# Copying columns of gathered rows in the third and last layer's passes instead of the second and last

**Profile.** How to read it: one execution, slowest core, us unless ns; L and a number is a source line. 1 busy time by engine, 2 the same in 40 slices (tenths; PEclk the granted TensorE clock), 3 DMA queues, 4 the chain that set the end, 5 groups by cost and what they waited for, 6 DMA issues and landing times.

```text
span 11398.7 us, 49869 instructions
## 1 busy us (share of the span) xinstructions
PE 963.7 (8%) x3313; PEld 683.1 (6%) x3313; DVE 7218.8 (63%) x6973; ACT 5405.5 (47%) x6327; POOL 8161.8 (72%) x8602
## 2 busy tenths in 40 slices
PE   4122222221000000030000001100000000000001
PEld 3111111110000000010000000100000000000001
DVE  8845555553888888859999997454544443333334
ACT  6244444442666666546666765333333333333332
POOL 2177777777777777667777776777777767777776
PEclk8555555655555555565555555555555555555555
DMA  8756666663666666646666665333333333333333
GB/s 307 275 193 204 202 207 199 205 201 110 213 212 215 211 216 210 200 147 225 221 225 222 223 224 171 92 110 113 110 113 110 113 96 105 108 108 107 105 108 98
DMA packets 918124, 1946.97 MB, mean 171 GB/s; under 512 B 336914, under 2 KB 552682, under 8 KB 917369
## 3 DMA queue, kind: packets, MB, share of 16 engines
q1 hardware_dynamic: 586976, 1132.18, 28.3%
q0 software_dynamic: 330704, 811.70, 24.2%
q10 hardware_dynamic: 144, 0.41, 0.0%
HBM read 1204.65 MB, written 741.68 MB: 171 GB/s over the span
## 4 chain that ended last, share of the span: by engine, by line
POOL 51%; issue 21%; DVE 13%; ACT 7%; DMA 5%; PE 1%; SPq 1%; POOLq 0%; DVEq 0%; ACTq 0%
POOL region L1413 48%; DVE work L1584 4%; ACT work L1678 3%; DVE psB L1484 3%; DMA region<-x,ix_s 2%; DVE psR L1569 2%; DVE psR L1577 2%; ACT psB L1615 1%; POOL work L1920 1%; DMA region<-start_rows_by_dst 1%; DVE region L686 1%; DVE region L687 1%; SPq L1742 1%; POOL start_rows_by_dst L1166 0%; POOL start_ed L1002 0%
## 5 line engine op out<-in xcount | busy, mean ns | idle before, releaser
L1584 DVE TENSOR_TENSOR_SCAN work<-work,psR 128x1792 f32<-128x1792 f32 (+2 forms) x496 | 1971.2, 3974 | 90.2 <-DVE ix_s L1503 54.6
L1413 POOL DMA_INDIRECT region<-kv,ix_s x1597 | 1511.3, 946 | 512.1 <-issue 480.2
L1413 POOL DMA_INDIRECT region<-qm,ix_s x1612 | 1523.1, 945 | 492.6 <-issue 490.5
L1413 POOL DMA_INDIRECT region<-k,ix_s x1612 | 1521.3, 944 | 491.3 <-issue 491.3
L1413 POOL DMA_INDIRECT region<-h,ix_s x1612 | 1520.8, 943 | 491.3 <-issue 491.3
L1413 POOL DMA_INDIRECT region<-x,ix_s x1597 | 1506.6, 943 | 498.6 <-issue 451.7
L1602 ACT COPY work<-region 128x1664 f32<-128x1664 f32 (+1 forms) x496 | 1162.5, 2344 | 1373.4 <-DMA region<-start_rows_by_dst 831.4
L1484 DVE TENSOR_TENSOR_SCAN psB<-psB,work 128x1792 f32<-128x1792 f32 (+1 forms) x496 | 1485.1, 2994 | 412.9 <-ACT psB L1615 375.9
L1678 ACT COPY work<-work 128x1664 f32<-128x1664 f32 (+2 forms) x496 | 1539.0, 3103 | 0.0
L1677 ACT COPY psR<-work 128x128 f32<-128x128 f32 (+2 forms) x496 | 189.5, 382 | 2441.6 <-DVEq L1585 2115.5
L1514 DVE TENSOR_TENSOR work<-region,psB 128x1664 f32<-128x1664 f32 x372 | 702.0, 1887 | 800.1 <-DMA region<-k,ix_s 528.8
(11 more groups left out here) (343 smaller groups left out, 5066.0 us busy)
## 6 DMA issues: line engine op xcount, KB each, us to landing
region<-start_rows_by_dst SPq DMA_DIRECT2D x248, 832.0 KB
state_p<-work SPq DMA_DIRECT2D x124, 936.0 KB, 4.1
state_p<-work SPq DMA_DIRECT2D x124, 884.0 KB, 3.9
region<-start_rows_by_src SPq DMA_DIRECT2D x124, 832.0 KB
start_rows_by_dst<-zero_t SPq DMA_DIRECT2D x62, 1664.0 KB, 7.7
state_pA<-work SPq DMA_DIRECT2D x124, 832.0 KB, 4.9
state_p<-work SPq DMA_DIRECT2D x124, 832.0 KB, 3.5
start_rows_by_src<-zero_t SPq DMA_DIRECT2D x1, 59904.0 KB, 163.6
```

The lines of the kernel that those rows point to most:

```text
L1413: g_.indirect_dma_start(to[b][:, k, 0:wd_s], None, q.tabs, bass.IndirectOffsetOnAxis(ap=ix_s[b][:, k:k + 1], axis=0))\
L1584: c.do(nc.vector.tensor_tensor_scan(q.st[:, 0:F * (K + 1)], decay_at(q, b)[:, 0:F * (K + 1)], summed[:, 0:F * (K + 1)], 0.0, ALU.mult, ALU ...
```

**Timings so far.**

| what | value |
|---|---|
| time, median of 3 (lowest to highest) | 11399.98 us (11398.78 to 11407.63) |
| the profiled execution: its time, its span | 11400.63 us, 11398.7 us |
| busy in the span: POOL, DVE, ACT, PE | 8161.8, 7218.8, 5405.5, 963.7 us |
| 5200 to 7050 us, inside p1: POOL, DVE, ACT busy, DMA share | 1366.45, 1712.41, 1274.20 us, 0.67 |
| 7250 to 9050 us, inside p2: POOL, DVE, ACT busy, DMA share | 1360.44, 890.23, 685.76 us, 0.36 |
| 9350 to 11250 us, inside p3: POOL, DVE, ACT busy, DMA share | 1436.09, 713.35, 608.37 us, 0.34 |
| line 1413 in the whole span, by table | kv (p1) x1597, qm (pA) x1612, k (pB) x1612, h (p2) x1612, x (p3) x1597 |

**Computes.**

```python
def layer1(node_features, edge_index, edge_features, Wq, bq, Wk, bk, Wv, bv, We, be, Wo, bo):   # the second layer
    sources, targets = edge_index
    q_t, k_s, v_s = q[targets], k[sources], v[sources]          # q, k, v: (6250, 8, 16)
    scores = jnp.sum(q_t * k_s, axis=-1) * scale + (edge_features @ We + be)
    max_s = jax.ops.segment_max(scores, targets, num_segments=n_nodes)
    e = jnp.exp(scores - max_s[targets])
    denom = jax.ops.segment_sum(e, targets, num_segments=n_nodes) + 1e-10
    weighted = ((e / denom[targets])[:, :, None] * v_s).reshape(scores.shape[0], -1)
    return jax.ops.segment_sum(weighted, targets, num_segments=n_nodes) @ Wo + bo

def layer2(x, edge_index, W, a_src, a_dst):                      # the third layer
    h = jnp.einsum('ni,hio->nho', x, W)                          # (6250, 4, 32)
    e = leaky_relu(e_src[src] + e_dst[dst], 0.2)
    exp_e = jnp.exp(e - jnp.maximum(segment_max(e, dst), 0.0)[dst])
    alpha = exp_e / (segment_sum(exp_e, dst)[dst] + EPS)
    return segment_sum(alpha[..., None] * h[src], dst).reshape(num_nodes, -1)

def layer3(x, edge_index, edge_weight, W1, b1, W2, b2):          # the last layer
    agg = segment_sum(edge_weight[:, None] * x[row], col)
    return leaky_relu((agg + x) @ W1.T + b1 + agg * x @ W2.T + b2, 0.2)
```

**Patch.** The table of passes that are copied ahead names p2 instead of p1; 15 columns in each of p2 and p3. A row of p2's table is 132 numbers; its copy reads 144 and so runs on into the next row. Every table gets one row more, which six small DMAs fill with zeros at the start of the program, and SyncE waits for them before the first copy. The rows of the DRAM buffer for copied columns are 288 numbers apart instead of 264.

```diff
-        qm0_t = dram("qm0", [NN * P, 264])
+        qm0_t = dram("qm0", [NN * P + 1, 264])
...
-        kv1_t = dram("kv1", [NN * P, 2 * D])
-        h2_t = dram("h2", [NN * P, D + 4])
+        kv1_t = dram("kv1", [NN * P + 1, 2 * D])
+        h2_t = dram("h2", [NN * P + 1, D + 4])
...
-        x3_t = dram("x3", [NN * P, D])
-        ahead_t = dram("rows_ahead", [OFTEN.cols, P, 264])
+        x3_t = dram("x3", [NN * P + 1, D])
+        ahead_t = dram("rows_ahead", [OFTEN.cols, P, 288])
...
-        AHEAD = {P1: OFTEN, P3: OFTEN}
+        AHEAD = {P2: OFTEN, P3: OFTEN}
+        COPIED = {P2: D + 16, P3: D}
...
+            for t in (qm0_t, kv1_t, h2_t, x3_t):
+                w = t.shape[1]
+                for c in range(0, w, 144):
+                    n = min(144, w - c)
+                    sp.dma_start(t[NN * P:NN * P + 1, c:c + n], ctz[:, 0:n]).then_inc(S("dummy_rows"), 16)
...
-        NDUMMY = 5
+        NDUMMY = 5 + 6
...
-            wd = q.tabs.shape[1]
-            sp.dma_start(ahead_t[j, r:r + 1, 0:wd], q.tabs[bass.ds(number, 1), :]).then_inc(S(f"row_ahead{column_number(q, j) % 2}"), 16)
+            d, wd = q.tabs.shape[1], COPIED[q]
+            row = q.tabs.rearrange("n d -> (n d)")[bass.ds(number * d, wd)].rearrange("(a d) -> a d", a=1)
+            sp.dma_start(ahead_t[j, r:r + 1, 0:wd], row).then_inc(S(f"row_ahead{column_number(q, j) % 2}"), 16)
...
             if q.ahead:
                 sp.wait_ge(S("numbers"), 4)
+                sp.wait_ge(S("dummy_rows"), 16 * NDUMMY)
```

**Predicted.** GpSimd's gathers were taken to bound the third layer's pass, and VectorE with stalls the second's until the copies go. 11400 - 18.7 - 7, with up to 2 back, gave 11375 us, range 11364 to 11392.

**After the run.** New time over old: 0.9975, so close to no change.

The changed kernel takes 11371.68 us, median of 16 runs (11367.31 to 11376.81); the kernel before takes 11400.12 us beside it (16 runs, 11395.57 to 11407.63). That is 28.4 us less, a ratio of 0.9975 with a 95% interval of 0.9967 to 0.9982.

What follows compares the result with a forecast made beforehand.

Steps and rivals of the forecast that it cites:

- 15 gathers less in the third layer's pass: Third layer's pass: GpSimd's back-to-back gathers set the end, so taking out 15 at 1.248 us each removes 18.7 us.
- The late loads: Third layer's pass: loads and stores that the added copies delay on SyncE were claimed to meet idle engines.
- The second layer's pass gets 7 us shorter, not 19 longer: Second layer's pass: without copies GpSimd becomes the limit by a hair, 2018 us against 2025, despite 15 gathers put back.
- The stalls come from SyncE's order and not from memory traffic: Second layer's pass: VectorE stalls because SyncE reads row numbers ahead of the load of starting rows, then issues copies for 11 us.
- The strongest way to the other side: Memory traffic causes VectorE's stalls: second layer's pass pays 18.8 us, third loses a few, end 11404 us; no own chance given.
- The 48 bytes more per copy: Third layer's pass: the longer copies were claimed to move nothing on the path.
- SyncE had room: Third layer's pass: 16 copies take SyncE about 11 us of a half's 16.2 us, so they fit.
- The six small DMAs and the wait: Start of the program: filling the extra table rows with zeros and waiting for it costs under 2 us.

**Why the prediction was right, and one of its steps wrong.**

The sum held: 11375 us was predicted and 11371.68 measured, 28.4 us less than before instead of 25. The main cause is two separate gains, in two passes with different limiters. In the third layer's pass the gathers of GpSimd set the pace, and 15 of 1612 went. In the second layer's pass SyncE's own work for the copies had made the loads of starting rows late and VectorE stall; without it the pass got shorter although GpSimd gathers 15 columns more.

**15 gathers less in the third layer's pass, 18.7 us: right.** With copies added in that pass to the kernel of before, which kept its others, the kernel took 16.7 us less; with the copies in that pass left out of the changed kernel it took 19.3 us more. The late loads met idle engines, as argued: from 7250 to 9180 us ScalarE waited 21.8 us in all for that pass's loads of start values (0.9 before), and VectorE still 688.3 us for gathers, so nothing of it is seen on the path.

```profile
DVE s_max L1538 <- DMA region<-h,ix_s: 688.3, 119, 8.4
...
ACT work L1608 <- DMA region<-start_ed: 21.8, 22, 2.4
```

**The second layer's pass gets 7 us shorter, not 19 longer: right in sign, mis-sized.** With copies in the last layer's pass alone the kernel took 10.6 us less than before (11390.95 against 11401.59), and that pass 11.1 us less. The estimate had 2025 us from the first gather to the last before (1597 at 1.268 us) and 2018 us without the copies (1612 at 1.252 us); measured were 2022.1 us and, in that run, 7021.0 - 5007.0 = 2014.0 us (1.250 us each). Both terms were 3 to 4 us too long, so their difference of 7 came near the measured 8.1 us in part by luck. The other 3 us are the pass's tail, which the estimate left out: the last gather of the pass was followed by the first of the next after 164.2 us before and 161.2 us in that run.

**The stalls come from SyncE's order and not from memory traffic: right.** Moving only the reading of row numbers behind the load of starting rows, with every copy kept, took 12.0 us off the kernel and 11.5 us off that pass. Copying the same number of bytes with one DMA in a half, right behind the load and without the reading, took 15.5 us off the kernel and 15.9 us off the pass, so the copied bytes were not what held the load up. So most of the loss was the 4 us of reading ahead of a load. Some 4 us more seem to go with SyncE's 11 us of copies in a half: that is from one trace of each, and the ranges of the two kernels' times overlap. What share of those 4 us the packets have, which were also fewer in that run, is left open. The strongest way to the other side needed the traffic to be the cause, and falls with it.

**The 48 bytes more per copy (144 numbers in place of the row's 132) move nothing on the path: wrong, and the largest miss.** They take 205 us off, and this step decides whether the change pays: with copies of 132 numbers the same kernel took 11576.83 us. The claim that SyncE had room rested on 11 us for 16 copies, read from the second layer's copies of 256 numbers, and was carried over to the third layer's row as if issue time didn't depend on the row's length. In the lengths measured it goes with how the length divides: 144 and 256 numbers, multiples of 16, take 492 ns of issue, 132 (12 pieces by the packet count) 729 ns, 140 (14 pieces) 761 ns. That a multiple of 64 bytes, or a power of two of pieces, is what counts would fit as well. With 132 numbers sixteen copies take 14.66 us instead of 10.95 us, a pair of halves takes SyncE 35.44 us against the gathers' 32.14 us, and SyncE sets the pace of the pass. The room itself was also smaller than the 5 us in each half that the step gave: the reading of row numbers takes 3.6 us of a pair here too, and with 144 numbers SyncE was idle for 5.0 us in a pair. The forecast came out only because the kernel that was forecast had the 144 and the copies it was read from have 256; by the reasons given, that is luck.

The Trainium skill, in "DMA: Bandwidth & Descriptors", section "Why a DMA increments its semaphore by 16 and not by 1", says that a DMA is split over the largest number up to 16 that divides the slowest dimension longer than 1 of both its sides, and that for one issued from a queue like SyncE's the issuing sequencer itself writes what is missing to 16 on the semaphore. The packets agree with the first part: 25, 29 and 33 for a copy of 132, 140 and 144 numbers, each twice 12, 14 or 16 and one more. The second part would explain why the two copies under 16 pieces take longer to issue than the one with 16; the issue times fit it, but no run here separates that write from the rest of the issue.

**The six small DMAs and the wait, under 2 us: not contradicted.** The first gather of the first pass started at 643.2 us in the changed kernel and at 643.6 us before. That start varies from 643.2 to 648.4 us over the five kernels with these DMAs and from 643.6 to 646.7 us over the three without, so a cost of 2 us can't be told apart.

**What to carry to other kernels.**

A queue that issues in order is an engine with a budget: add up its issues and register reads per turn of the loop, and put the load with the nearest deadline ahead of them. Here 4 us of reading ahead of one load cost 12 us in a pass in which VectorE was busy for 93% of the time, and nothing showed in the pass with idle engines. Before moving many small DMAs, read the issue time from copies of exactly that length, and try a length that divides by 16; rounding 132 numbers up to 144 was worth 205 us. And where two engines run nearly level (here VectorE with 16.19 us a half and the gathers with 16.25 us), work can be moved back to the apparent bottleneck at no cost as long as the other engine's stalls go with it.

**What the runs showed of the hardware.**

- The issue time of a one-row DRAM to DRAM copy from SyncE doesn't grow with its bytes: 492 ns (median) for 128, 144 and 256 numbers, 729 ns for 132 and 761 ns for 140.
- One DMA of 16 rows in 64-byte pieces took SyncE 1.15 us to issue, 16 DMAs of one row 11 us.
- Reading 32 row numbers into SyncE's registers took 3.6 us (median, in the second layer's pass before).
- In two of the eight profiled executions (each kernel was profiled once) GpSimd's gathers took 2 to 3 ns longer in all five passes: the median for table k was 944 ns in six and 947 ns in two. That is 20 us of the span, as much as one of this change's parts, so two profiled spans aren't compared without a look at an untouched pass.
